# A graph update between two stages: who adds the bias, when the judgement's product runs, and where clears and z's transfers stand

### What is the reference?

```python
h = jnp.maximum(_layernorm(x, axis=-1), 0.0)
summed = jax.ops.segment_sum(h[src], dst, num_segments=N)
deg = jax.ops.segment_sum(jnp.ones((src.shape[0],), h.dtype), dst, num_segments=N)
h_N = summed / jnp.maximum(deg, 1.0)[:, None]
x = x + jnp.concatenate([h, h_N], axis=1) @ W + b

h = jnp.maximum(_layernorm(x, axis=-1), 0.0)
zmax = jnp.max(h, axis=-1, keepdims=True)
q = 0.95 * zmax[src] * e1 + e0          # e0, e1: the two rows of each edge
sum_q, sum_ac = segment_sum(q, dst), segment_sum(e1, dst)
h_new = 0.2 * h + 0.8 * sum_q / (sum_ac + 1e-6)
out = x + jnp.where(deg[:, None] > 0, h_new, h)
```

### Which lines change?

In the judged update VectorE adds the bias to `xs`, one group of tiles ahead of each of the first seven of the eight parts of the first stage's last window; GpSimd does not add it in the update any more, and `center` does not wait for it. The judgement's product on TensorE comes after the last projection, and the VectorE operations that use it after the last `reduce`. GpSimd clears `z_tiles` and `square` and makes the iota in the update, ahead of its clear of `acc`, and not at the start of the last stage. `z`'s write and read back are issued by ScalarE, and SyncE starts the loads of the last stage without waiting for them or for the clears.

```diff
@@ -153,6 +153,7 @@
             prepare(nc, sem, m, x, W, b, src, dst)
             window_sums(nc, sem, m, src, dst)
         m["acc"] = sb("acc", [P, 2, NP])
+        m["square"], m["z_tiles"], m["iota64"] = sb("square", [2 * RT, ER, SQ], FP16), sb("z_tiles", [ST, P]), sb("iota64_i", [P, D], I32)
         update_nodes(nc, sem, m, True)
         irregular = nc.values_load(m["irregular"][0:1, 0:1], min_val=0, max_val=8 * P)
         with nc.If(irregular > 0):
@@ -824,8 +825,11 @@
                     dve.wait_ge(g_steps, u + 1)
                     nc.vector.tensor_tensor(m["sums"][:, bass.ds(u, 1), 0:H1], g_parts[:, 0:H1].unsqueeze(1), g_parts[:, H1:2 * H1].unsqueeze(1), ALU.add).then_inc(g_added, 1)
 
-                def one_hots(t, u=None, q=None):
+                def one_hots(t, u=None, q=None, bias=False):
                     for i in range(WT):
+                        if bias and i < T // TG:
+                            xs = m["xs"][:, i * TG:(i + 1) * TG, :]
+                            nc.vector.tensor_tensor(xs, xs, m["bias"][:].unsqueeze(1).to_broadcast([P, TG, D]), ALU.add)
                         if u is not None and i == 0:
                             group_hot(u, q)
                         dve.wait_ge(squared, t * WT + (i + 1 + WS))
@@ -849,7 +853,7 @@
                     for q in range(QG):
                         one_hots(u * QG + (q + 2), u, q)
                 one_hots(NW - 2)
-                one_hots(NW - 1)
+                one_hots(NW - 1, bias=True)
                 judge_starts()
                 add_parts(GT)
 
@@ -991,8 +995,7 @@
 
         acc = m["acc"]
         et = sb("et", [P, ER, SB, SJ, F2])
-        square = sb("square", [2 * RT, ER, SQ], FP16)
-        iota_i = sb("iota64_i", [P, D], I32)
+        square, z_tiles, iota_i = m["square"], m["z_tiles"], m["iota64"]
         iota = sb("iota64", [P, D])
         rel = m["rel"]
 
@@ -1000,7 +1003,6 @@
         zrest = sb("zrest", [P, 3, ST])
         zstep = sb("zstep", [P, 2, ST])
         z_turned = sb("z_turned", [T, P])
-        z_tiles = sb("z_tiles", [ST, P])
         flat = m["sums"][:].rearrange("p t f -> p (t f)")
         hot_dst = flat[:, 0:EH * SK * 2 * SW].rearrange("p (b j a w) -> p b j a w", j=SK, a=2, w=SW)
         at_lo = EH * SK * 2 * SW
@@ -1013,9 +1015,9 @@
         ps_z = [ps(f"ps_z{i}") for i in range(2)]
         ps_acc = [ps(f"ps_acc{i}") for i in range(2)]
         ps_turn = [ps(f"ps_turn{i}") for i in range(2)]
-        consts, z_split, rel_masked = (sem("b_" + k) for k in ("consts", "z_split", "rel_masked"))
+        z_split, rel_masked = (sem("b_" + k) for k in ("z_split", "rel_masked"))
         z_turns, z_steps, z_moved = (sem("b_" + k) for k in ("z_turns", "z_steps", "z_moved"))
-        rest, h_scaled, square_zero, placed = sem("b_rest"), sem("b_h_scaled"), sem("b_square_zero"), sem("b_placed")
+        rest, h_scaled, placed = sem("b_rest"), sem("b_h_scaled"), sem("b_placed")
         part_out, part_turned = sem("b_part_out"), sem("b_part_turned")
         edges_in = [sem(f"b_edges_in{k}") for k in range(ER)]
         squares_in = [sem(f"b_squares_in{k}") for k in range(ER)]
@@ -1044,13 +1046,6 @@
             @block.sync
             def _(sp):
                 sp.sem_inc(summed, ER)
-                sp.wait_ge(z_steps, 1)
-                sp.dma_start(m["z_flat_dram"].rearrange("(t p) -> t p", p=P), z_turned[:]).then_inc(z_moved, 16)
-                sp.wait_ge(z_moved, 16)
-                sp.wait_ge(square_zero, 1)
-                sp.dma_start(z_tiles[:, 0:SL], m["z_flat_dram"][0:N].rearrange("(t l) -> t l", l=SL)).then_inc(z_moved, 16)
-                sp.wait_ge(square_zero, 2)
-
                 def load(s, r):
                     sp.wait_ge(summed, s + 1)
                     for k in range(2):
@@ -1121,6 +1116,10 @@
             def _(act):
                 act.sem_inc(z_spread, 2)
                 act.sem_inc(part_turned, 2)
+                act.wait_ge(z_steps, 1)
+                act.dma_start(m["z_flat_dram"].rearrange("(t p) -> t p", p=P), z_turned[:]).then_inc(z_moved, 16)
+                act.wait_ge(z_moved, 16)
+                act.dma_start(z_tiles[:, 0:SL], m["z_flat_dram"][0:N].rearrange("(t l) -> t l", l=SL)).then_inc(z_moved, 16)
 
                 def one_hot(s, r):
                     act.wait_ge(squared, s + 1)
@@ -1146,7 +1145,6 @@
                 dve.sem_inc(z_ready, 2)
                 dve.wait_ge(z_turns, 1)
                 nc.vector.tensor_copy(z_turned[:], ps_turn[0][0:T, 0:P]).then_inc(z_steps, 1)
-                dve.wait_ge(consts, 1)
                 nc.vector.tensor_copy(iota[:], iota_i[:]).then_inc(z_steps, 1)
                 dve.wait_ge(z_turns, 2)
                 nc.vector.tensor_tensor(zrest[:, 0, :], ps_turn[1][:, 0:ST], m["far"][:], ALU.add).then_inc(z_steps, 1)
@@ -1206,9 +1204,6 @@
 
             @block.gpsimd
             def _(pool):
-                nc.gpsimd.iota(iota_i[:], [[1, D]], base=0, channel_multiplier=0).then_inc(consts, 1)
-                nc.gpsimd.memset(z_tiles[:], 0.0).then_inc(square_zero, 1)
-                nc.gpsimd.memset(square[:].rearrange("p r e -> p (r e)").bitcast(F32), 0.0).then_inc(square_zero, 1)
                 nc.gpsimd.affine_select(out=rel[:, SN - 1, :, :], in_=rel[:, SN - 1, :, :], compare_op=ALU.is_ge, fill=-1.0,
                                         base=-SO, pattern=[[SH, SB], [1, SJ]], channel_multiplier=SJ).then_inc(rel_masked, 1)
 
@@ -1334,15 +1329,12 @@
 
                 nc.vector.reduce_sum(counted[:, 0:1], m["bad"][:], AX.X).then_inc(deg_summed, 1)
                 nc.vector.reduce_sum(counted[:, 1:2], m["deg"][:], AX.X).then_inc(deg_summed, 1)
-                dve.wait_ge(deg_total, 1)
-                nc.vector.tensor_scalar(lost[:, 0:1], ps_judge[:, 1:2], float(E), None, ALU.not_equal).then_inc(judged, 1)
-                dve.wait_ge(judged, 1)
-                nc.vector.tensor_tensor(m["irregular"][:], ps_judge[:, 0:1], lost[:, 0:1], ALU.add)
 
             def center(g):
                 tiles = slice(g * TG, (g + 1) * TG)
                 dve.wait_ge(projected, g + 1)
-                dve.wait_ge(with_bias, g + 1)
+                if not judge:
+                    dve.wait_ge(with_bias, g + 1)
                 nc.vector.tensor_tensor(m["xs"][:, tiles, :], m["xs"][:, tiles, :], psY[g % 2][:, 0:TG, :], ALU.add).then_inc(x_updated, 1)
                 dve.wait_ge(x_updated, g + 1)
                 nc.vector.reduce_sum(total[:, tiles], m["xs"][:, tiles, :], AX.X).then_inc(x_summed, 1)
@@ -1362,6 +1354,11 @@
                 if g >= 1:
                     reduce(g - 1)
             reduce(G - 1)
+            if judge:
+                dve.wait_ge(deg_total, 1)
+                nc.vector.tensor_scalar(lost[:, 0:1], ps_judge[:, 1:2], float(E), None, ALU.not_equal).then_inc(judged, 1)
+                dve.wait_ge(judged, 1)
+                nc.vector.tensor_tensor(m["irregular"][:], ps_judge[:, 0:1], lost[:, 0:1], ALU.add)
             dve.wait_ge(root, 1)
             nc.vector.reciprocal(rstd, total).then_inc(root_inv, 1)
             dve.wait_ge(root_inv, 1)
@@ -1381,10 +1378,6 @@
                     last = nc.tensor.matmul(psY[g % 2][:, k, :], catT[:, g % 2, k, :], m["W"][:], start=True, stop=True)
                 last.then_inc(projected, 1)
 
-            if judge:
-                pe.wait_ge(deg_summed, 2)
-                pe.wait_ge(ones_set, 1)
-                nc.tensor.matmul(ps_judge[:], ones[:], counted[:], start=True, stop=True).then_inc(deg_total, 1)
             for g in range(G):
                 pe.wait_ge(n_scaled, g + 1)
                 pe.wait_ge(h_copied, g + 1)
@@ -1396,6 +1389,10 @@
                 if g >= 1:
                     project(g - 1)
             project(G - 1)
+            if judge:
+                pe.wait_ge(deg_summed, 2)
+                pe.wait_ge(ones_set, 1)
+                nc.tensor.matmul(ps_judge[:], ones[:], counted[:], start=True, stop=True).then_inc(deg_total, 1)
 
         @block.scalar
         def _(act):
@@ -1426,9 +1423,14 @@
         @block.gpsimd
         def _(pool):
             nc.gpsimd.memset(ones[:], 1.0).then_inc(ones_set, 1)
-            for g in range(G):
-                x = m["xs"][:, g * TG:(g + 1) * TG, :]
-                nc.gpsimd.tensor_tensor(x, x, m["bias"][:].unsqueeze(1).to_broadcast([P, TG, D]), ALU.add).then_inc(with_bias, 1)
+            if judge:
+                nc.gpsimd.memset(m["z_tiles"][:], 0.0)
+                nc.gpsimd.memset(m["square"][:].rearrange("p r e -> p (r e)").bitcast(F32), 0.0)
+                nc.gpsimd.iota(m["iota64"][:], [[1, D]], base=0, channel_multiplier=0)
+            else:
+                for g in range(G):
+                    x = m["xs"][:, g * TG:(g + 1) * TG, :]
+                    nc.gpsimd.tensor_tensor(x, x, m["bias"][:].unsqueeze(1).to_broadcast([P, TG, D]), ALU.add).then_inc(with_bias, 1)
             nc.gpsimd.memset(m["acc"][:], 0.0)
```

### Where does the old version spend its time?

The page is one execution under the profiler, slowest core; times in us unless marked ns, Lnnn a source line. Parts: engine busy times, 40 slices in busy tenths (PEclk is TensorE's granted clock), DMA queues, the critical chain, the costliest instruction groups (busy, mean ns, idle before and its releaser), DMA issues. The chain is left out here.

```text
span 1106.9 us, 44728 instructions
## 1 busy us (share of the span) xinstructions
PE 998.5 (90%) x14477; PEld 762.0 (69%) x14477; DVE 839.5 (76%) x3103; ACT 811.5 (73%) x1229; POOL 525.4 (47%) x679
## 2 busy tenths in 40 slices
PE   1386999999999999999999953999999999999996
PEld 1155777777777777777777752777777777777776
DVE  8785888888888888888888775666565666655657
ACT  3474888888888888888888743677777777777754
POOL 5437766676767666666661073522222222222217
PEclk9998999999999999999999975999999999999999
DMA  8162222222222222222220203988988889989842
GB/s 207 34 96 44 45 41 43 40 43 43 43 42 41 43 41 43 41 42 41 41 42 14 78 1 122 286 279 282 281 284 279 282 280 280 284 278 284 279 129 59
DMA packets 156539, 142.75 MB, mean 129 GB/s; under 512 B 36780, under 2 KB 148677, under 8 KB 156401
## 3 DMA queue, kind: packets, MB, share of 16 engines
q1 hardware_dynamic: 140721, 119.56, 35.7%
q0 software_dynamic: 12560, 21.10, 10.1%
q10 hardware_dynamic: 3220, 1.61, 0.7%
HBM read 134.45 MB, written 7.78 MB: 128 GB/s over the span
## 5 line engine op out<-in xcount | busy, mean ns | idle before, releaser
L753 POOL DMA_INDIRECT g_rows<-h_dram,g_src x360 | 348.2, 967 | 167.4 <-issue 112.8
L836 DVE TENSOR_SCALAR hot_key<-iota,w_keys 128x294 bf16<-128x294 f16 (+4 forms) x1600 | 409.8, 324 | 12.2 <-DVE w_keys L832 0.4
L901 PE MATMUL ps_counts<-hot_key,hot_src 128*128 128x294 bf16 (+3 forms) x2240 | 300.6, 273 | 10.8 <-issue 10.5
L963 ACT CAST counts<-ps_counts 128x784 f16<-128x784 f32 x320 | 261.6, 817 | 33.5 <-PE ps_counts L901 31.1
L952 ACT ACTIVATE hot_src<-ps_wsq 128x640 bf16<-128x640 f32 x320 | 226.2, 707 | 70.9 <-DVE w_keys L832 52.1
L876 PE MATMUL ps_sums<-h,counts 128*128 128x194 bf16 x1960 | 254.5, 247 | 0.6 <-ACT parts L940 0.6
L1128 ACT ACTIVATE sums<-ps_square,low_bias 128x1024 f16<-128x1024 f32 x202 | 224.9, 1114 | 16.4 <-PE ps_square L1079 12.3
L901 PEld LDWEIGHTS ps_counts<-hot_key,hot_src 128*128 128x128 bf16 x2240 | 192.8, 98 | 58.3 <-issue 19.9
L1225 POOL TENSOR_TENSOR sums<-sums,zsrc 128x128 f32<-128x128 f32 x202 | 82.0, 406 | 297.3 <-DVE zsrc L1167 297.3
L876 PEld LDWEIGHTS ps_sums<-h,counts 128*128 128x128 f16 x1960 | 166.0, 98 | 39.8 <-ACT counts L963 0.8
L1087 PEld LDWEIGHTS ps_z<-zpart,sums 128*128 128x128 f16 x4848 | 139.2, 96 | 46.6 <-issue 46.6
(11 more groups left out here) (233 smaller groups left out, 835.7 us busy)
## 6 DMA issues: line engine op xcount, KB each, us to landing
et<-in_edge_attr_2x_dram SPq DMA_DIRECT2D x202, 512.0 KB, 4.5
square<-lows_dram SPq DMA_DIRECT2D x404, 5.0 KB
g_rows<-h_dram,g_src POOLq DMA_INDIRECT x360
w_rows<-rows_dram SPq DMA_DIRECT2D x320, 10.0 KB
h_dram<-h POOLq DMA_DIRECT2D x7, 339.5 KB, 9.3
lows_dram<-lows SPq DMA_DIRECT2D x5, 402.8 KB
rows_dram<-rows SPq DMA_DIRECT2D x4, 402.8 KB
out_dram<-tmp SPq DMA_DIRECT2D x3, 512.0 KB
```

Of the source, the lines that this page charges most:

```text
L753: pool.indirect_dma_start(g_rows[:, q % 2, c, :], None, m["h3_dram"], bass.IndirectOffsetOnAxis(g_src[:, q, c:c + 1].bitcast(U32), 0)).the ...
L836: last = nc.vector.tensor_scalar(hot_key[:, i % OS, AT[j]:AT[j + 1]], iota[:, lo * T:hi * T], float(i % KM * KS), keys[:, i % 2, j:j + 1], ...
L901: last = nc.tensor.matmul(ps_counts[i % BS][:, b, (lo - b * WB) * T:(hi - b * WB) * T], hot_src[:, i % OS, j, :], hot_key[:, i % OS, at:at ...
L963: nc.scalar.copy(counts[:, half, :, i * WD:(i + 1) * WD].rearrange("p c (b d) -> p c b d", b=2), ps_counts[i % BS][:, :, 0:WB * T].rearran ...
```

### How fast was the old version?

| what | value |
|---|---|
| time, median of 3 | 1117.51 us (1117.11 to 1118.6) |
| the profiled execution's own time | 1108.73 us |
| its span | 1106.9 us |
| TensorE, share of the span | 90% |
| VectorE, share of the span | 76% |
| ScalarE, share of the span | 73% |
| GpSimd, share of the span | 47% |

### Faster or slower?

The edit cost 0.55% of the run time.

The changed kernel is slower, by 0.55%. Over 42 executions of each, the one before took 1116.09 us in the median (1106.56 to 1119.95), the changed one 1117.88 us (1114.25 to 1130.28). The ratio of changed to before is 1.0055, with a 95% interval of 1.0036 to 1.0075: 6 us at 1116 us. Each kernel's times fall into two clusters some 9 us apart, less sharply after the change, around 1108.1 and 1117.1 us before (19 and 23 executions, split at 1113) and around 1116.6 and 1125.3 us after (30 and 12, split at 1121), so that each cluster of the changed kernel lies 8.2 to 8.5 us above its counterpart, while the two medians come from different clusters and lie only 1.8 us apart.

The account below looks back on a forecast made before the run. It took a chain of stages, paced by TensorE in the first stage's last windows, with VectorE nearly full from centring on. Its terms, +2.7 - 8.1 + 0.3 - 1.0 = -6.1 us, gave 1111.4 us, range 1107.5 to 1115.0.

Parts of the forecast that it names:

- the sentence that the clears do not slow VectorE: Update: GpSimd's clears leave VectorE's operations at speed, since under the clear of acc they still took 0.62 us.
- Bias in the last window: First stage's last window: seven VectorE bias additions of 0.62 us, less 0.23 us free time each, add 2.7 us.
- Judgement's product and scalings: Update: moving product and bias brings scalings from 8.49 to about 4.3 us and starts centring 8.1 us earlier.
- The judgement's two operations before the last reciprocal: End of the update: two VectorE operations now stand before the last reciprocal, 0.3 us lost.
- z's way: Last stage: loads start 3 us earlier, z's two small transfers may take 1 to 2 us longer; 1 us gained.
- The other side: Update, last stage: scalings cost 1.21 us without GpSimd too, bias adds 6.9, z loses 2; about 1122 us; slower: chance 0.04.

Follow-up runs that it names:

- the kernel with both losses undone: Changed kernel, but GpSimd's clears wait for VectorE's degree operations and SyncE issues z's transfers ahead of the loads; 1103.44 us, ratio 0.9891 to before.

### Why was the prediction wrong?

It forecast 1111.4 us (1107.5 to 1115.0), faster by over 0.2% with a chance of 0.86, slower with 0.04. The kernel became 0.55% slower, and its median of 1117.88 us lies above the range.

**The main cause.** The 128x49 copy of the degree, with which VectorE opens the update, took 12.62 us instead of 0.21, because GpSimd's clears ran beside it. The update starts with this copy, so all of it came 12.4 us later. Made to wait until VectorE's first small operations were done, the same clears held nothing up: the copy took 0.21 us, and the kernel 1107.01 us, a ratio of 0.9937 to before where the change as made had 1.0055. Moving only the bias off GpSimd, which brings its clear of `acc` to the front, held the copy for 10.59 us and slowed the kernel before by 0.60%.

**The step that failed** was the sentence that the clears do not slow VectorE, since under the clear of `acc` its operations still took 0.62 us. The row was true and the conclusion was too wide. What ran under that clear before were the last of the scalings (0.61 us), `TENSOR_TENSOR`s with an operand in PSUM, reductions, and `SCALAR_TENSOR_TENSOR`s. What the change put beside the clears was a copy from SBUF to SBUF, and no such operation had run under the clear of `acc`.

The trace of before did show two such operations beside other clears, and both ended with the clear: in the setup a converting copy of only 110x5 elements took 1.73 us and ended at 8.94 us, as a clear ended at 8.92; at the start of the last stage the conversion of the iota (128x64) took 0.54 us and ended at 678.12 us, as the clear of `square` ended at 678.06. The additions on GpSimd held `tensor_scalar`s too: at the start of the update the two on 128x49 took 1.01 and 0.67 us, and 0.19 and 0.13 us once GpSimd was done. Each of the two ended within 0.05 us of the end of an addition (638.68 and 639.77 us, against 638.63 and 639.73). The prediction used the same contention for the scalings as something the change removes, and did not ask which operations of VectorE the new neighbour would stop. Its 1.21 us each is a mean: five of the seven scalings took 1.54 us, the first and the last 0.61.

The Trainium skill, "SBUF — State Buffer", section "Who interferes with whom", says that copies and `tensor_scalar` can enter a mode that uses two ports and then contend with GpSimd, that the one that comes first keeps the shared pair for its whole instruction, that a `tensor_tensor` with both inputs in SBUF contends only with GpSimd instructions that read SBUF, and that reductions never do. The traces agree in which operations are held: the copy took 12.62 us beside clears, five scalings 1.54 us beside additions, a scaling 0.61 us beside a clear, a reduction 0.62 us beside a clear. They differ in how long: the copy waited through four GpSimd instructions and not one, and here the measurement decides. Which mode VectorE took no trace shows.

**Bias in the last window:** forecast 0.62 us per addition and 2.7 us lost; measured 0.62 us, and 0.21 us per part (1.84 instead of 1.63 us), 1.5 us in all. The duration was right, the loss half as large.

**Judgement's product and scalings:** forecast scalings of 4.3 us and a first centring 8.1 us earlier; measured 3.84 us and, in the kernel with the clears waiting, 9.7 us earlier after the start of the update. The mechanism was right; with TensorE's clock still at full for the first 14 transposes (1.75 us instead of 3.25) it gave more than forecast, and in the kernel with both losses undone, where the clock fell during them (2.69 us), 8.2 us. In the change as made it is hidden behind the hold: 12.4 us lost, 8.1 won back. The judgement's two operations before the last reciprocal were forecast at 0.3 us and cost 0.25 (0.07 us from the root to the reciprocal before, 0.32 after).

**z's way:** forecast 1 to 2 us longer for the transfers and 1 us gained for the start of the last stage; measured 4.5 us longer (8.77 instead of 4.26) and 2.9 us lost, and 4.4 us lost in the kernel with the clears waiting. The sign was wrong. The wait for the second block's `square` did vanish, which gave 1.6 us back (from the transpose after the read back to the first product 2.72 us instead of 4.29), but `z` itself came 4.5 us later. Each of the two dependent transfers was issued while 512 KB loads were under way, and each paid for it. With them issued by SyncE ahead of the loads the first product with `z` came 8.3 us after its transposition again, 8.55 before the change. Issuer and order were not tried apart. By the Trainium skill, "DMA: Bandwidth & Descriptors", section "Queues, rings and completion order", each DMA engine turns between the queues it has work for after a whole packet; on another queue (ScalarE's) a transfer thus takes turns with the loads and does not pass them. The traces agree in that both transfers slowed, 3.4 and 4.6 us against 1.8 and 1.7, with the DMA engines' busy share at 0.56 and 1.05 against 0.08; they do not show the packets.

**The other side, as it was named,** was not what happened: it took VectorE's 1.21 us for a price without GpSimd, and the additions took 0.62. Only its 2 us lost by `z` behind the loads went the right way (2.9). It foresaw a slower kernel, but not for the reason that made it so.

**The sum as it turned out,** from the traces and with the clock's part left out: +1.5 (last window) + 12.4 (copy) - 8.1 (first centring after the copy) + 0.3 (judgement) + 2.9 (`z`) = +9.0 us. The times before and after each lie in two clusters some 9 us apart, and between like clusters the changed kernel took 8.2 to 8.5 us more. The ratio over all executions, 6 us, is smaller because fewer of the changed kernel's executions fell into the upper cluster (12 of 42, against 23 of 42 before). Without the copy's 12.4 us the sum would be -3.4. In the kernel with the clears waiting the centring gained 9.7 us and `z` lost 4.4, which makes -3.5; between like clusters it took 3.1 and 4.4 us less than before, and 0.63%, 7 us, less in the ratio over all executions. So without the held copy the kernel would have gained little more than half of the forecast 6.1 us, above all because `z` lost 4.4 us where 1 was to be gained.

**Not the cause:** the changed kernel's profiled execution had TensorE's clock at 0.50 through the update, which made the way from the first centring to `z`'s transposition 31.88 us instead of 23.55. The same 31.8 us stood in the kernel with both losses undone, which took 1103.44 us, and 23.8 us in the one that kept the held copy and had only `z` moved back. So the half clock and the two losses do not go together.

### What carries over to other kernels?

Before moving a clear, or anything off GpSimd that leaves a clear in front, list what VectorE runs beside it by kind. Here a small copy from SBUF to SBUF waited for the whole run of GpSimd's clears, and two `tensor_scalar`s from SBUF to SBUF waited for the end of an addition, while reductions, operations with an operand in PSUM and, beside clears, those with two SBUF operands did not wait. A row that shows one kind unhurt says nothing of another. A small transfer on the path is best issued ahead of the bulk loads, above all where two of them depend on each other; beside them on another engine's queue it was slowed here.

### What did the runs show of the hardware?

- The held copy did not get in between two GpSimd instructions: four came one after the other (0.20, 1.80, 0.18 and 10.54 us) while VectorE waited through all of them, though it was ready 10 ns after the first had begun. It moved 49 elements per partition. Beside GpSimd's bias additions in the kernel before, VectorE did get in between two: its `tensor_scalar`s ended with the first and the second of the seven additions, and its five slow scalings and GpSimd's additions went on in turns, one of each every 1.47 us. At the start of the last stage of that kernel the conversion of the iota ended with the clear of `square` (678.12 and 678.06 us), though GpSimd's next instruction had begun at 678.04. Why VectorE did not get in between the four here stays open.
- TensorE's granted clock stayed at 0.50 through 31 us of the changed kernel's update (651.5 to 682.5 us) in which TensorE was busy without a break, and rose to 1.00 early in another kernel with the same pause of 15.67 us ahead (the changed one with `z`'s transfers issued by SyncE ahead of the loads: first transpose at 648.88 us, clock 1.00 from 654 us). It costs 8.0 to 8.4 us here. The times' two clusters lie some 9 us apart and differ in the mean granted clock (0.974 to 0.979 and 0.963 to 0.968 in 23 executions of the kernel before), so it is the likely cause. Where in an execution the clock was low is known only from the six traces, and no kernel sets it. Whether the change alters how often it happens (23 of 42 executions in the upper cluster before, 12 of 42 after) stays open.
- A transfer of 49 rows of 512 bytes, 1.8 us from its issue to that of the next when the DMA engines are free, took 3.4 us beside 512 KB loads, and the read of it 4.6 instead of 1.7 us.
